# Local attention: values as weights of the PV products, their result feature-major, probabilities divided ahead of their turn

**Profiler page.** The page is one execution under the profiler, slowest core; times in us unless marked ns, Lnnn a source line. Parts: engine busy times, 40 slices in busy tenths (PEclk is TensorE's granted clock), DMA queues, the critical chain, the costliest instruction groups (busy, mean ns, idle before and its releaser), DMA issues.

```text
span 4070.8 us, 183578 instructions
## 1 busy us (share of the span) xinstructions
PE 3761.7 (92%) x69352; PEld 2874.1 (71%) x69352; DVE 2672.2 (66%) x5354; ACT 2862.4 (70%) x10702; POOL 2153.3 (53%) x2032
## 2 busy tenths in 40 slices
PE   7999984899997999988999979999889999799998
PEld 5777753788845888647888458886478885588864
DVE  4343434788836888547888358885478883688853
ACT  3555542788855888647888558887478885588873
POOL 1000016577735777646777356776457774567730
PEclk8889986999998999989999989999899999899999
DMA  0000012455514455324554134553245551355530
GB/s 32 0 0 0 0 48 77 110 128 129 127 36 107 123 129 130 97 57 110 127 132 124 38 103 122 128 128 104 59 102 128 129 128 46 84 126 126 128 99 21
DMA packets 209996, 368.69 MB, mean 91 GB/s; under 512 B 23922, under 2 KB 83571, under 8 KB 207251
## 3 DMA queue, kind: packets, MB, share of 16 engines
q1 hardware_dynamic: 209812, 366.25, 35.2%
HBM read 236.00 MB, written 104.99 MB: 84 GB/s over the span
## 4 chain that ended last, share of the span: by engine, by line
PE 86%; issue 5%; ACT 3%; DVE 2%; DMA 2%; POOL 1%; SPq 1%; POOLq 0%; DVEq 0%; ACTq 0%
PE tr L1189 18%; PE po L1300 9%; PE pj L1170 7%; PE sc L1244 7%; PE po L1264 7%; PE pj L1171 6%; PE pj L1172 6%; PE sc L1103 3%; PE po L1373 3%; PE sc L1239 2%; PE tr L1086 2%; PE po L1141 2%; PE sc L1351 2%; PE sc L1357 2%; PE tr L1351 2%
## 5 line engine op out<-in xcount | busy, mean ns | idle before, releaser
L487 POOL TENSOR_TENSOR t<-t,rn 128x512 f32<-128x512 f32 x768 | 793.2, 1043 | 634.6 <-ACT rn L663 619.0
L480 POOL TENSOR_TENSOR t<-t 128x512 f32<-128x512 f32 x768 | 984.9, 1282 | 216.2 <-DVE t L896 215.6
L674 ACT ACTIVATE pr<-sc,nbias 128x64 f32<-128x64 f32 x3072 | 941.6, 340 | 162.7 <-DVE nbias L903 162.1
L674 ACT ACTIVATION_READ_ACCUMULATOR pr<-sc,nbias 128x1 f32 x3072 | 713.8, 232 | 0.0
L894 DVE TENSOR_TENSOR t<-pj,tab 128x512 f32<-128x512 f32 x768 | 526.8, 686 | 224.0 <-ACT sq L621 199.7
L1170 PE MATMUL pj<-w_hi,xs_hi 128*128 128x512 f32 x1152 | 573.8, 498 | 108.0 <-DMA xs_lo<-XL 67.5
L621 ACT ACTIVATE sq<-pj 128x512 f32<-128x512 f32 x768 | 482.6, 628 | 170.6 <-PE pj L1172 163.2
L878 DVE TENSOR_REDUCE ss<-sq 128x8 f32<-128x512 f32 x768 | 520.0, 678 | 41.4 <-ACT sq L621 41.4
L1171 PE MATMUL pj<-w_lo,xs_hi 128*128 128x512 f32 x1152 | 469.4, 407 | 4.6 <-issue 4.6
L1172 PE MATMUL pj<-w_hi,xs_lo 128*128 128x512 f32 x1152 | 468.2, 406 | 0.0
L1189 PE MATMUL tr<-ident,t 128*128 128x128 f32 x3072 | 451.7, 281 | 12.5 <-POOL t L487 12.5
(11 more groups left out here) (143 smaller groups left out, 6667.4 us busy)
## 6 DMA issues: line engine op xcount, KB each, us to landing
vW<-v_rows SPq DMA_DIRECT2D x384, 512.0 KB
v_rows<-vN SPq DMA_DIRECT2D x192, 512.0 KB, 2.6
tab<-in_tab SPq DMA_DIRECT2D x6, 2048.0 KB, 10.4
xs_hi<-N SPq DMA_DIRECT2D x384, 32.0 KB, 4.9
xs_lo<-XL SPq DMA_DIRECT2D x384, 32.0 KB, 4.6
X<-in_wqkv SPq DMA_DIRECT2D x6, 1536.0 KB, 10.9
wo<-in_wo SPq DMA_DIRECT2D x6, 512.0 KB, 3.8
w<-in_w SPq DMA_DIRECT2D x6, 384.0 KB, 10.2
```

The costliest lines, as they stand in the source:

```text
L480: pool.tensor_tensor(t1[:, n, :], t1[:, n, :], t2[:, n % 2, :], ALU.add).then_inc(added, 1)
L487: pool.tensor_tensor(each, each, rn[:, n, :].unsqueeze(2).broadcast_to([P, 8, DH]), ALU.mult).then_inc(rotated, 1)
L674: last = act.activation(pr[:, p, a, :], sc[a][:, KEYS * p:KEYS * p + KEYS], ACT.Exp, bias=nbias[:, u:u + 1], accum_out=rsum[:, u:u + 1])
```

**Starting point.**

| | before |
|---|---|
| median of 3 runs | 4082.59 us (4078.89 to 4112.21) |
| the profiled execution, its own time | 4072.64 us |
| its span | 4070.8 us |
| granted TensorE clock, mean | 0.947 |
| PE busy | 3761.7 us, 92% |
| ScalarE busy | 2862.4 us, 70% |
| VectorE busy | 2672.2 us, 66% |
| GpSimd busy | 2153.3 us, 53% |
| GpSimd multiply of 128 x 512 by a broadcast column (L487) | mean 1043 ns, 768 times |
| turns of q and k (L1189 `tr<-ident,t`) | mean 281 ns, 3072 times |

**Reference program.**

```python
DIM, DEPTH, HEADS, DIM_HEAD, WINDOW, INNER, QK_SCALE = 128, 6, 16, 64, 32, 1024, 8.0
def local_attention(q, k, v):          # look(): previous window and this one, 64 keys
    bk2, bv2 = (look(bk), look(bv))
    mask = (it < jb) | (it > jb + w) | (jb == -1)
    sim = jnp.einsum('bhwie,bhwje->bhwij', bq, bk2) * QK_SCALE
    sim = jnp.where(mask, -jnp.finfo(sim.dtype).max, sim)
    attn = jax.nn.softmax(sim, -1)
    out = jnp.einsum('bhwij,bhwje->bhwie', attn, bv2)
    return out.reshape(b, h, n, d)
def attn_layer(x, Wqkv, qs, ksc, Wo):
    q, k, v = jnp.split(x @ Wqkv, 3, -1)      # then heads apart
    q = l2norm(q) * qs
    k = l2norm(k) * ksc
    q = q * cos * scale + rotate_half(q) * sin * scale
    k = k * cos * inv + rotate_half(k) * sin * inv
    return local_attention(q, k, v).transpose(0, 2, 1, 3).reshape(b, n, INNER) @ Wo
for i in range(DEPTH):
    x = attn_layer(shift_tokens(x), Wqkv[i], q_scale[i], k_scale[i], Wo[i]) + x
    x = ffn_layer(shift_tokens(x), ln_g[i], ln_b[i], W1[i], b1[i], W2[i], b2[i]) + x
```

**Modification.** The probabilities are divided by their sums on GpSimd, in two halves, before TensorE turns them. The products with the values take the values as weights (64 keys x 64 features) and the turned probabilities as the moving operand (32 tokens), so that their result has features on partitions; VectorE copies it from PSUM to `oT`, and the turns of the output and ScalarE's copies of them are gone. The passes are split by head pairs into two halves, the second of which runs in the next step, as does the second half of the v projection. The queues of all engines are reordered, each half of `tr` is used in turn, and `wo` is stored in its given order.

```diff
--- before.py
+++ after.py
@@ -496,18 +492,30 @@
                                        keep[:, bass.ds(s - 1, 1)].unsqueeze(2).broadcast_to([P, PAIRS, WIN]),
                                        ALU.mult).then_inc(looked_back, 1)
 
-                if mid:
-                    normalise(3, g - 1)
+                def divide(j):
+
+                    pool.wait_ge(rec_ready, g - 1)
+                    part = pr[:, 4 * j:4 * j + 4, :, :]
+                    pool.tensor_tensor(part, part,
+                                       rrec[:, :].rearrange("q (a p) -> q p a", a=2)[:, 4 * j:4 * j + 4, :]
+                                       .unsqueeze(3).broadcast_to([P, 4, 2, KEYS]), ALU.mult).then_inc(p_divided, 1)
+
                 if front:
                     add(0)
+                if back:
+                    divide(0)
+                    divide(1)
+                if front:
                     add(1)
+                    add(2)
                     normalise(0, g)
                     normalise(1, g)
-                    add(2)
+                    add(3)
+                if mid:
+                    look_back()
+                if front:
                     normalise(2, g)
-                    add(3)
...
-                if tail:
-                    turned_o(0)
                 if front:
                     squared(0)
-                if tail:
-                    turned_o(1)
                 if back:
                     exponentials(2, g - 2, 2)
                 if front:
                     squared(1)
-                if mid:
-                    turned_q(1, g - 1, 1)
                 if back:
                     exponentials(3, g - 2, 2)
                 if mid:
+                    turned_q(0)
+                    turned_q(1)
+                if front:
+                    squared(2)
+                if mid:
                     turned_k(0)
-                if front:
-                    squared(2)
-                if mid:
                     turned_k(1)
+                if front:
+                    squared(3)
                 if back:
                     turned_p(0)
                 if front:
-                    squared(3)
+                    root()
                 if back:
                     turned_p(1)
...
                 if mid:
+                    exponentials(0, g - 1, 1)
                     exponentials(1, g - 1, 1)
-                if front:
...
-                def scaled(a):
-
-                    if since >= 3:
-                        dve.wait_ge(oT_ready, 2 * g + a - 5)
-                    dve.wait_ge(rec_ready, g - 1)
-                    dve.wait_ge(pv_done, 2 * g + a - 3)
-                    dve.tensor_tensor(oN[:, a, :].rearrange("p (h d) -> p h d", d=DH),
-                                      po[a][:, :].rearrange("p (h d) -> p h d", d=DH),
-                                      rrec[:, 8 * a:8 * a + 8].unsqueeze(2).broadcast_to([P, 8, DH]),
-                                      ALU.mult).then_inc(o_scaled, 1)
+                def outputs(j):
+
+                    dve.wait_ge(pv_done, 2 * g + j - 3)
+                    dve.tensor_copy(oT[:, 4 * j:4 * j + 4, :],
+                                    po[j][:, :].rearrange("p (a n) -> p a n", n=BLK)).then_inc(oT_copied, 1)
...
+                if back:
+
+                    if tail:
+                        dve.wait_ge(p_divided, 2 * g - 4)
+                    dve.wait_ge(exp_done, 4 * g - 4)
+                    dve.reciprocal(rrec[:, :], rsum[:, :]).then_inc(rec_ready, 1)
+                if front:
+                    squares(1)
+                    rotate(2)
+                    squares(2)
+                    squares(3)
+
+                    dve.wait_ge(ss_ready, 4 * g + 4)
+                    dve.tensor_scalar(ss[:, :, :], ss[:, :, :], NORM_FLOOR, None, ALU.max).then_inc(floored, 1)
+                if mid:
+                    maxima(0)
                 if tail:
                     at = block_col(s - 3)
...
                 if front:
-                    squares(1)
-                if back:
-
-                    if tail:
-                        dve.wait_ge(o_scaled, 2 * g - 4)
-                    dve.wait_ge(exp_done, 4 * g - 4)
-                    dve.reciprocal(rrec[:, :], rsum[:, :]).then_inc(rec_ready, 1)
-                if front:
-                    squares(2)
-                    rotate(2)
-                    squares(3)
-
-                    dve.wait_ge(ss_ready, 4 * g + 4)
-                    dve.tensor_scalar(ss[:, :, :], ss[:, :, :], NORM_FLOOR, None, ALU.max).then_inc(floored, 1)
-                if mid:
-                    maxima(0)
-                if front:
                     rotate(3)
-                if back:
-                    scaled(0)
-                    scaled(1)
+                if mid:
+                    maxima(1)
+                if back:
...
                     dve.tensor_copy(vN[:, par, 1, :], pj[1][:, :]).then_inc(v_copied_odd, 1)
-                if mid:
-                    maxima(1)
+                if back:
+                    outputs(1)
...
-                def three_products(out, at):
+                def three_products(out, at, buf):
 
                     cols = slice(at, at + 512)
-                    pe.matmul(out, xs_hi[:, par, :], w_hi[:, cols], start=True, stop=False)
-                    pe.matmul(out, xs_hi[:, par, :], w_lo[:, cols], start=False, stop=False)
-                    return pe.matmul(out, xs_lo[:, par, :], w_hi[:, cols], start=False, stop=True)
+                    pe.matmul(out, xs_hi[:, buf, :], w_hi[:, cols], start=True, stop=False)
+                    pe.matmul(out, xs_hi[:, buf, :], w_lo[:, cols], start=False, stop=False)
+                    return pe.matmul(out, xs_lo[:, buf, :], w_hi[:, cols], start=False, stop=True)
...
+                def turn_q(n):
+
+                    pe.wait_ge(rotated, 4 * g + n - 3)
+                    turn(tr[n], lambda p: t1[:, n, p * P:(p + 1) * P], qT_ready)
...
+                def turn_k(n):
+
+                    pe.wait_ge(qT_copied, 2 * g + n - 1)
+                    pe.wait_ge(rotated, 4 * g + n - 1)
+                    turn(tr[n], lambda p: t1[:, 2 + n, p * P:(p + 1) * P], kT_ready)
+
+                def turn_p(j):
+                    if mid and j == 0:
-                def turn_p(j):
-                    if mid:
-                        pe.wait_ge(kT_copied, 2 * g + j - 1)
-                    else:
-                        pe.wait_ge(oT_copied, 2 * g - 4 - j)
-                    pe.wait_ge(exp_done, 4 * g - 4)
-                    turn(tr_bank["p", j], lambda p: pr[:, 4 * j + p, :, :].rearrange("p a n -> p (a n)"), pT_ready)
-
-                def turn_o(a):
-                    if a == 1 and since <= NBLK:
-                        pe.wait_ge(qT_copied, 2 * g - 1)
-                    pe.wait_ge(o_scaled, 2 * g + a - 5)
-                    turn(tr_bank["o", a], lambda p: oN[:, a, p * P:(p + 1) * P], oT_ready)
+                    pe.wait_ge(p_divided, 2 * g + j - 3)
+                    turn(tr[j], lambda p: pr[:, 4 * j + p, :, :].rearrange("p a n -> p (a n)"), pT_ready)
 
...
+                def head_outputs(j, buf):
+
+                    for p in range(4 * j, 4 * j + 4):
                         for w in range(WINS):
                             for a in range(2):
                                 rows = slice(64 * a, 64 * a + 64)
-                                last = pe.matmul(po[a][WIN * w:WIN * w + WIN, DH * p:DH * p + DH],
-                                                 pT[rows, p, WIN * w:WIN * w + WIN],
-                                                 vW[rows, par, w, DH * p:DH * p + DH], start=True, stop=True)
-                                if p == PAIRS - 1 and w == WINS - 1:
-                                    last.then_inc(pv_done, 1)
-
-                if tail:
-                    turn_o(0)
+                                col = BLK * (p % 4) + WIN * w
+                                last = pe.matmul(po[j][rows, col:col + WIN], vW[rows, buf, w, DH * p:DH * p + DH],
+                                                 pT[rows, p, WIN * w:WIN * w + WIN], start=True, stop=True)
+                    last.then_inc(pv_done, 1)
+
                 if front:
 
                     pe.wait_ge(xs_staged[par], STAGED * (base // 2 + s // 2 + 1))
                     project(0)
+                if mid:
+
+                    pe.wait_ge(t2_ready, 4 * g)
+                    three_products(pj[1][:, :], 2 * INNER + 512, 1 - par).then_inc(v_ready, 1)
                 if tail:
-                    turn_o(1)
+
+                    pe.wait_ge(pT_copied, 2 * g - 4)
+                    pe.sem_inc(passed, 1)
+                    head_outputs(1, 1 - par)
+                if mid:
+                    turn_q(0)
                 if front:
                     project(1)
...
                 if mid:
-                    turn_q(1, g - 1)
-                    turn_k(0)
```

(124 more changed lines are left out.)

**After the run.** New time over old: 1.0812, so slower.

The changed kernel takes 4423.15 us (median of 4 runs, 4392.12 to 4450.8), against 4080.74 us (4 runs, 4078.89 to 4112.21) before: ratio 1.0812, 95% interval 1.0766 to 1.0858, so 8% slower. The forecast was 4060 us, between 3955 and 4235 us.

A forecast was written before the change was run, and what follows sets the result against it. TensorE's queue was taken to bound each step: turns -0.72 us, products +0.56 us, an added wait 0.05 us, sum -0.11 us. Times 192 steps that is about -20 us, giving 4060 us, range 3955 to 4235 us.

The forecast's parts named there:

- TensorE alone sets the pace: In full flow PE is 100% busy at clock 1.00, so a 13.32 us step is worth what its queue is worth.
- The two turns of the output: Removed from TensorE's queue, each 0.36 us from its start to the next product's: -0.72 us a step.
- GpSimd's added multiplies: Two of about 1.04 us a step, GpSimd 26% free; the turn of P's first half waits for one, 0.05 us allowed.
- the term for the products: Probabilities times values: 128 records, 64-column loads, row halves loading side by side, 64 pairs x 31 ns = 1.97 us from 1.41: +0.56 us.
- The strongest way to slower: Loads in the products with the values cost 45 ns a pair, 2.88 us; with the added wait +0.8 us a step, 4235 us.

**Why the prediction was wrong.**

**What bounds the step was read rightly.** The forecast said that in full flow TensorE alone sets the pace, so that a step is worth what its queue is worth. In the trace after, TensorE is busy 100.00 of 100 us at a granted clock of 1.00, and the step went from 13.32 to 15.04 us, which over 192 steps is 330 of the measured 342 us. The two turns of the output (0.72 us) did leave the queue. TensorE hardly waited for GpSimd's added multiplies (1.06 us each): 2.8 us in 6 waits over the whole span, where 0.05 us a step was allowed.

**The main cause: with the values as weights each record loads 64 columns into one of only two tiles of the array.** The pass of 128 records went from 1.41 to 3.97 us, +2.56 us a step, more than three times what the turns gave back. The runs fit a tile that takes one such record per 62 ns, so that two tiles side by side take one per 31 ns. Before, the 32-column loads of the turned probabilities went round eight tiles, at 11 ns a record. With the same loads spread over four tiles, the kernel otherwise as changed but for banks and copies of the result and a wait for these copies, 64 records took 1.07 us in place of 1.98 us (16.7 ns each). With two tiles and separate banks for the two row halves it stayed at 1.98 us, and with twice the streamed columns under the same loads at 2.02 us. So it is neither the bank nor the stream, and not a load path that all tiles share. The number of tiles and the width of the load count about alike: 31 to 16.7 ns a record from two tiles to four, and 16.7 to 9.5 ns from loads of 64 columns to loads of 32 (128 records in 1.22 us), four tiles in both. The old pass, with loads of 32 columns over eight tiles, was no faster than that, at 11 ns a record. With the old roles alone put back the pass fell to 1.6 us, and the kernel from 4423.15 to 4199.52 us.

The Trainium skill, "TensorE: Matmul & The Clock Gate", section "LDWEIGHTS (loading the stationary operand)", gives a load's time as its columns divided by 1.2, in ns: 53 ns for 64 columns as an estimate by that page. The traces have 62 to 67 ns a tile and record, which is 16 to 26% more; whether the load alone takes that, or something between two records as well, no run here shows. The Trainium skill, "TensorEngine Tiling (Array Packing)", section "Key Properties", says that different tiles can load weights and multiply in parallel; the fall from 31 to 16.7 ns with four tiles for two agrees.

**The step that failed is the term for the products, +0.56 us, which measured +2.56 us.** The forecast took 31 ns for a record with a 64-column load, from the first attention's products, and then halved it, because the two row halves would load side by side. But those products already alternate between the two column halves of the array, by the kernel's code: 31 ns was the rate of two tiles at work, and the new pass, whose row half and column half go together, also has two. The figure was right (31 ns a record, then and now), the halving was not. Undone, the same rows give 128 x 31 ns = 3.97 us, a step of 13.32 - 0.72 + 2.56 + 0.05 = 15.21 us and 192 x 1.89 = 363 us more, 4444 us, against 4423 measured. The strongest way to slower that was named, 2.88 us for the pass and 4235 us, had the right place and too small a size: it took the load from turns of 128 columns and halved it likewise.

**The loss isn't the whole story of the change.** The kernel with the old roles of the operands, the divided probabilities and no turns of the output was still slower than the first by 3.1%, because the deferred second half of the v projection closes a loop through the store and reload of the values and the DMA queue of the next input, 14.02 us long. At a step of 15.04 us that loop is hidden, so it has no part in the measured 8%. With that projection put back as well the waits for the input went, and the kernel took 3999.05 us, 0.9796 (0.9761 to 0.9831) of the first. Both of these runs leave out the turns of the output, which the old roles need, so they are no kernels to use. They show that about 2% was to be had if the products had kept their price with the turns gone and the projection had stayed in its step. It was the turns that brought this: at 0.72 us a step they are worth 138 us by my estimate (192 x 0.72), more than the 87 us gained, so the rest of the change brings nothing of its own.

**What to carry to other kernels.**

When the operands of small products are swapped, count for each order the weight columns of a record and the tiles that the records go round, and price a record as the time that it holds one tile over the number of tiles, which held here from 31 ns a record down to about 10 ns and not below; the streamed columns may be nearly free, as 64 for 32 were here. A rate read from another pass is only good with its own number of tiles beside it. And an operation moved to a later step should be followed round through every queue behind it: here its cost would have shown only once the larger loss was mended.

**What was unexpected of the hardware.**

Twice the streamed columns (64 for 32) in the same two tiles changed 64 records from 1.98 to 2.02 us. I had expected 7 to 13 ns more for a record. And with loads of 32 columns eight tiles and 64 streamed columns (the pass before) gave 11 ns a record, four tiles and 32 streamed columns 9.5 ns: twice the tiles brought nothing, as if about 10 ns were a floor of its own. No run tells the tiles from the streamed columns there.

With each load split into two of 32 columns, so 256 records in place of 128 for the pass, the kernel took 5551.2 us, and TensorE stood idle for long stretches for "issue", 2.17 and 4.39 us at a time. Waits of TensorE over the whole span of that kernel, and the DMA queues of its page:

```profile
PE sc L1205 <- issue: 390.0, 95, 5.2
PE pj L1157 <- issue: 365.9, 84, 5.2
PE po L1221 <- issue: 351.7, 260, 4.2
```

```profile
q8 instruction: 851, 13.94, 1.2%
```

These are 1108 us, where the changed kernel had 55.6 us of them (43.4 before the scores, 12.2 before the products with the values): most of the 1128 us between the two kernels. Behind such a pause the granted clock was down as well: 0.50, its level of 1.2 GHz, from 1618 to 1626 us, where a product of a projection is 0.63 us long in place of 0.39 us, and 0.851 in the mean over the span. In the changed kernel the same queue moved 1.85 MB in 113 packets. That the longer loop body was fetched again in every pass of the loop is my reading of the two packet counts; no run here varied the length alone.
